# Second layer's experts: slots that know their pair, results scattered unit by unit to a table of pairs and loaded plainly

### What is the reference?

```python
logits = x_tokens @ router_w + router_b
vals, idx = jax.lax.top_k(jax.nn.softmax(logits, axis=-1), 2)
vals = vals / (jnp.sum(vals, axis=-1, keepdims=True) + 1e-09)
idx_flat, vals_flat = idx.reshape(NK), vals.reshape(NK)
oh_e = jax.nn.one_hot(idx_flat, E)
pos = (jnp.cumsum(oh_e, axis=0) * oh_e).sum(axis=1) - 1
within = (pos < C)
pos_c = jnp.clip(pos, 0, C - 1)
x_pair = x_tokens[token_ids] * within[:, None]
expert_inputs = jnp.zeros((E, C, d)).at[idx_flat, pos_c].add(x_pair)
expert_outputs = jax.vmap(_mlp)(expert_inputs, w_gate, w_up, w_down)   # silu(h @ wg) * (h @ wu) @ wd
gathered = expert_outputs[idx_flat, pos_c] * (vals_flat * within)[:, None]
return x + _mlp(x, sw_gate, sw_up, sw_down) + gathered.reshape(N, K, d).sum(axis=1)
```

### Which lines change?

Each row in `expert_rows` grows from 128 to 130 numbers. Number 128 is the row of the token's first pair in a table of pairs (two rows for each token), less 8192; number 129 is the code of its second expert. After a unit's rows are loaded, VectorE works out from these two where each slot's result belongs: the row of its pair, or, for an empty slot, a row of its own behind the table. GpSimd scatters the unit's result there, tile by tile, from four buffers instead of two. When all are sent, SyncE loads the table to SBUF in eight plain loads of 512 KB. The indices for reading, the stores by slots and the gathers are gone. The table of pairs is cleared in the second stage, by eight DMAs, and the clearing of the longer rows is split into 20.

```diff
+    cols["home"] = 2 * TILES * p[:, None] + 2 * np.arange(TILES)[None] - 2 * TILES * P
+    cols["slot_no"] = P * np.arange(80)[None] + p[:, None]
...
+ROW = P + 2
...
+    pair_rows = ys[0:2 * TILES * P].rearrange("(p t n) d -> p t n d", t=TILES, n=2)
...
+    def buffer_sent(eng, n):
+
+        if n >= 4:
+            eng.wait_ge(sent_home[n % 4].sem, sent_home[n % 4].at(sent[n % 4][n]))
...
             if n >= 4:
                 sp.wait_ge(turned.sem, turned.at(n - 3))
-            sp.dma_start(a["rows"][:, n % 4, 0:m * P].rearrange("p (j d) -> p j d", d=P),
+                sp.wait_ge(homes_ready.sem, homes_ready.at(n - 3))
+            sp.dma_start(a["rows"][:, n % 4, 0:m * ROW].rearrange("p (j d) -> p j d", d=ROW),
                          xs[j * P:(j + m) * P].rearrange("(j p) d -> p j d", p=P)).then_inc(in_slots[n % 4].sem, 16)
...
-        for u in range(groups, groups + 3):
+        for u in range(groups, NU):
             load(u)
-        for u in range(groups, NU):
-            if u + 3 < NU:
-                load(u + 3)
-            store(u)
...
+        all_sent(sp)
+        y_read(sp, groups - 1)
+        for g in range(groups):
+            sp.dma_start(gathered[:, 4 * g:4 * g + 4], pair_rows[:, 4 * g:4 * g + 4]).then_inc(came[g].sem, 16)
...
-        for t in range(TILES):
-            for n in range(2):
-                pool.indirect_dma_start(gathered[:, t, n, :], None, ys, bass.IndirectOffsetOnAxis(ap=get_no[:, n, t:t + 1], axis=0)
-                                        ).then_inc(came[t // 4].sem, 16)
+        pool.wait_ge(k.homes_cleared, 16 * (2 * TILES * P // 1024))
+        for u in range(groups, NU):
+            n, (e, j, m) = u - groups, units[u]
+            pool.wait_ge(homes_ready.sem, homes_ready.at(n + 1))
+            y_read(pool, u)
+            for i in range(m):
+                at = 3 * (n % 4) + i
+                pool.indirect_dma_start(ys, bass.IndirectOffsetOnAxis(ap=home_at[:, at:at + 1], axis=0),
+                                        a["y"][:, n % 4, i * P:(i + 1) * P], None).then_inc(sent_home[n % 4].sem, 16)
...
+            dve.tensor_copy(a["xn"][:, CT * c:CT * c + CT, P + 1], code[:, 1, :])
...
-            link(dve.tensor_scalar(read, pos, float(C - 1), None, ALU.min))
-            dve.scalar_tensor_tensor(a["slot"], a["code"], -float(C), a["pos"], ALU.mult, ALU.add)
-            link(dve.scalar_tensor_tensor(a["read"], a["code"], -float(C), a["read"], ALU.mult, ALU.add))
+            link(dve.scalar_tensor_tensor(a["slot"], a["code"], -float(C), a["pos"], ALU.mult, ALU.add))
...
-            dve.tensor_scalar(get_no[:, :, cols], read, float(SLOTS), None, ALU.add)
...
+        def homes(u):
+
+            n, (e, j, m) = u - groups, units[u]
+            extra = a["rows"][:, n % 4, 0:m * ROW].rearrange("p (j d) -> p j d", d=ROW)
+            empty, home = a["empty"][:, 0:m], a["home"][:, 0:m]
+            dve.wait_ge(in_slots[n % 4].sem, in_slots[n % 4].at(16 * (n // 4 + 1)))
+            buffer_sent(dve, n)
+            if n:
+                dve.wait_ge(homes_ready.sem, homes_ready.at(n))
+            dve.scalar_tensor_tensor(empty, extra[:, :, P], 0.0, k.c("slot_no")[:, j:j + m], ALU.is_equal, ALU.mult)
+            link(dve.scalar_tensor_tensor(home, extra[:, :, P + 1], float(E - e), extra[:, :, P], ALU.is_equal, ALU.add))
+            link(dve.tensor_tensor(home, home, empty, ALU.add))
+            dve.tensor_scalar(home_at[:, 3 * (n % 4):3 * (n % 4) + m], home, float(2 * TILES * P), None, ALU.add
+                              ).then_inc(homes_ready.sem, 1)
...
             if u < NU:
                 hidden(u, 1)
+            if u + 1 < NU and not shared(u + 1):
+                homes(u + 1)
...
         def clear_expert_rows(sp):
-            for n in range(10):
...
+            for n in range(20):
...
+            for n in range(2 * TILES * P // 1024):
+                sp.dma_start(dram["expert_out"][1024 * n:1024 * (n + 1)].rearrange("(p j) d -> p (j d)", p=P),
+                             dram["ctx4"][TILES, :, 0:1024]).then_inc(k.homes_cleared, 16)
```

More of the change, by code:

```diff
@@ L2642, in routed_by_slots @@
     a = k.scratch({
-        "xn": [P, TILES, P], "xnT": [P, TILES, P], "rows": [P, 4, 3 * P], "xT": [P, 2, 3 * P], "gate": [P, 2, 512],
-        "h": [P, 4, 512], "y": [P, 2, 3 * P], "lg": [P, CT * E], "pr": [P, CT * E], "t": [P, 2 * CT * E], "oh": [P, 2 * CT * E],
+        "xn": [P, TILES, ROW], "xnT": [P, TILES, P], "rows": [P, 4, 3 * ROW], "xT": [P, 2, 3 * P], "gate": [P, 2, 512],
+        "h": [P, 4, 512], "y": [P, 4, 3 * P], "lg": [P, CT * E], "pr": [P, CT * E], "t": [P, 2 * CT * E], "oh": [P, 2 * CT * E],
         "sel": [P, CT * E], "carry": [P, E], "sum": [P, E], "stat": [P, CT, 6], "mv": [P, CT, 2], "ve": [P, CT], "rstd": [P, CT],
         "nm": [P, CT], "rs": [P, CT], "top": [P, 2 * CT], "code": [P, 2 * CT], "w": [P, 2 * CT], "pos": [P, 2 * CT],
-        "inside": [P, 2 * CT], "slot": [P, 2 * CT], "read": [P, 2 * CT], "weights": [P, 2 * TILES]})
-    put_at, get_at = k.sb("slots_written", [P, 2 * TILES], U32), k.sb("slots_read", [P, 2 * TILES], U32)
+        "inside": [P, 2 * CT], "slot": [P, 2 * CT], "weights": [P, 2 * TILES], "empty": [P, 3], "home": [P, 3]})
+    put_at, home_at = k.sb("slots_written", [P, 2 * TILES], U32), k.sb("rows_home", [P, 4 * 3], U32)
     gathered = k.area[:, 0:2 * TILES * P].rearrange("p (t n d) -> p t n d", t=TILES, n=2)
@@ L2656, in routed_by_slots @@
     tmp, oh = (a[n].rearrange("p (n t e) -> p n t e", n=2, e=E) for n in ("t", "oh"))
-    top, code, w, pos, inside, slot, read, weights, put_no, get_no = (
-        both(t) for t in (a["top"], a["code"], a["w"], a["pos"], a["inside"], a["slot"], a["read"], a["weights"],
-                          put_at[:, :], get_at[:, :]))
+    top, code, w, pos, inside, slot, weights, put_no = (
+        both(t) for t in (a["top"], a["code"], a["w"], a["pos"], a["inside"], a["slot"], a["weights"], put_at[:, :]))
+    pair_rows = ys[0:2 * TILES * P].rearrange("(p t n) d -> p t n d", t=TILES, n=2)
     backwards, pair_no = k.c("expert_backwards"), both(k.c("pair_no"))
@@ L2669, in routed_by_slots @@
     shared = lambda u: u < groups
-    STEPS = 27
-    link_sem = Once(k.sig("vector_step"), 1 + STEPS * CHUNKS + 3 * groups)
+    STEPS = 26
+    link_sem = Once(k.sig("vector_step"), 1 + STEPS * CHUNKS + 3 * groups + 2 * (NU - groups))
     var, pool_step, rstd = (Once(k.sig(n), CHUNKS) for n in ("ln_var_ready", "pool_ln_step", "ln_rstd_ready"))
@@ L2683, in routed_by_slots, with all_sent @@
     y_added, y_copied = Once(k.sig("y_read"), groups), Once(k.sig("y_copied"), NU - groups)
-    put_back = [Once(k.sig(f"expert_out_stored_{b}"), 16 * (NU - groups) // 2) for b in range(2)]
-    came = [Once(k.plain_sig(f"gathered_{g}"), 16 * 8) for g in range(groups)]
+    homes_ready = Once(k.sig("row_homes_ready"), NU - groups)
+    sent = [[16 * sum(units[groups + i][2] for i in range(b, n, 4)) for n in range(NU - groups + 1)] for b in range(4)]
+    sent_home = [Once(k.plain_sig(f"rows_sent_home_{b}"), sent[b][-1]) for b in range(4)]
+    came = [Once(k.plain_sig(f"pairs_loaded_{g}"), 16) for g in range(groups)]
+    def buffer_sent(eng, n):
+        if n >= 4:
+            eng.wait_ge(sent_home[n % 4].sem, sent_home[n % 4].at(sent[n % 4][n]))
+    def all_sent(eng):
+        for b in range(4):
+            eng.wait_ge(sent_home[b].sem, sent_home[b].at(sent[b][-1]))
     def y_read(eng, u):
@@ L2699, in load @@
                 sp.wait_ge(turned.sem, turned.at(n - 3))
-            sp.dma_start(a["rows"][:, n % 4, 0:m * P].rearrange("p (j d) -> p j d", d=P),
+                sp.wait_ge(homes_ready.sem, homes_ready.at(n - 3))
+            sp.dma_start(a["rows"][:, n % 4, 0:m * ROW].rearrange("p (j d) -> p j d", d=ROW),
                          xs[j * P:(j + m) * P].rearrange("(j p) d -> p j d", p=P)).then_inc(in_slots[n % 4].sem, 16)
[L2703 to L2707, removed]
         sp.wait_ge(scattered.sem, scattered.at(16 * 2 * TILES))
-        for u in range(groups, groups + 3):
+        for u in range(groups, NU):
             load(u)
-        for u in range(groups, NU):
-            if u + 3 < NU:
-                load(u + 3)
-            store(u)
-        for b in range(2):
-            sp.wait_ge(put_back[b].sem, put_back[b].at(put_back[b].n))
+        all_sent(sp)
+        y_read(sp, groups - 1)
+        for g in range(groups):
+            sp.dma_start(gathered[:, 4 * g:4 * g + 4], pair_rows[:, 4 * g:4 * g + 4]).then_inc(came[g].sem, 16)
     def pool(pool):
@@ L2733, in pool @@
         root(0)
-        pool.wait_ge(k.rows_cleared, 160)
+        pool.wait_ge(k.rows_cleared, 320)
         for c in range(CHUNKS):
@@ L2754, in turn_x @@
             for j in range(4):
-                mm = pe.transpose(XT[g % 2][:, j * P:(j + 1) * P], a["xn"][:, 4 * g + j, :], k.c("ident"))
+                mm = pe.transpose(XT[g % 2][:, j * P:(j + 1) * P], a["xn"][:, 4 * g + j, 0:P], k.c("ident"))
```

(32 more changed lines are left out.)

### Where does the old version spend its time?

One profiled execution on the slowest core, in us unless ns is written; L12 is line 12 of the kernel. 1 busy time (PEld: TensorE's weight loads), 2 busy tenths in 40 slices (PEclk: granted clock), 3 DMA queues, 4 the chain that ended last, 5 costly groups with the idle time before them and its releaser, 6 DMA issues.

```text
span 5167.2 us, 141323 instructions
## 1 busy us (share of the span) xinstructions
PE 4622.0 (89%) x50169; PEld 3665.1 (71%) x50169; DVE 3170.0 (61%) x9513; ACT 2153.5 (42%) x5339; POOL 1854.0 (36%) x2796
## 2 busy tenths in 40 slices
PE   6999999989999999895929999777999998988999
PEld 4777777779957777674717777665577777876776
DVE  5777777756546666465426665774466657874443
ACT  2444444422224444341305555342255555543333
POOL 3555555511013333345053443880034434430000
PEclk9999999999989999996969999898899998988999
DMA  1000000040001000000221110002211100006665
GB/s 71 18 18 18 18 17 18 18 140 2 1 17 31 31 29 29 1 0 30 76 55 34 33 33 25 0 0 55 57 34 33 33 25 1 0 0 128 142 145 133
DMA packets 112438, 199.72 MB, mean 39 GB/s; under 512 B 13315, under 2 KB 54659, under 8 KB 111259
## 3 DMA queue, kind: packets, MB, share of 16 engines
q1 hardware_dynamic: 108147, 188.67, 14.1%
q0 software_dynamic: 4096, 8.40, 0.6%
HBM read 183.29 MB, written 18.97 MB: 39 GB/s over the span
## 4 chain that ended last, share of the span: by engine, by line
PE 75%; DVE 9%; issue 6%; ACT 4%; POOL 4%; DMA 1%; POOLq 1%; DVEq 0%; ACTq 0%; SPq 0%
PE psum_banks L561 6%; PE psum_banks L3099 6%; PE psum_banks L3108 5%; PE psum_banks L566 5%; PE psum_banks L626 4%; PE psum_banks L670 4%; PE psum_banks L677 3%; PE psum_banks L1646 3%; PE psum_banks L630 3%; PE psum_banks L1681 2%; PE psum_banks L2127 2%; PE psum_banks L2794 2%; PE psum_banks L1622 2%; ACT scratch L1764 1%; PE psum_banks L2114 1%
## 5 line engine op out<-in xcount | busy, mean ns | idle before, releaser
L793 DVE TENSOR_REDUCE scratch<-psum_banks 128x2 f32<-128x514 f32 x768 | 531.6, 692 | 402.0 <-PE psum_banks L561 397.9
L712 ACT ACTIVATE scratch<-psum_banks 128x512 f32<-128x512 f32 x768 | 458.7, 597 | 490.6 <-PE psum_banks L571 478.1
L566 PE MATMUL psum_banks<-scratch 32*128 32x128 f32 x6144 | 637.8, 309 | 8.1 <-ACT scratch L712 6.1
L561 PE MATMUL psum_banks<-scratch 32*128 32x257 f32 x3072 | 571.8, 437 | 50.8 <-DVE scratch L794 50.8
L566 PEld LDWEIGHTS psum_banks<-scratch 32*128 32x128 f32 x6144 | 475.2, 185 | 17.3 <-ACT scratch L712 8.6
L3108 PEld LDWEIGHTS psum_banks<-w_L_ffn_down,scratch 128*128 128x128 f32 (+1 forms) x2560 | 335.8, 193 | 156.3 <-issue 127.3
L561 PEld LDWEIGHTS psum_banks<-scratch 32*128 32x128 f32 x3072 | 253.7, 187 | 270.9 <-issue 172.2
L3099 PE MATMUL psum_banks<-scratch,w_L_ffn_up 128*128 128x512 f32 (+1 forms) x752 | 383.7, 605 | 7.5 <-DVE scratch L3286 7.5
L3286 DVE TENSOR_TENSOR scratch<-scratch 128x512 f32<-128x512 f32 x304 | 210.3, 692 | 267.6 <-ACT scratch L3152 233.3
L3152 ACT ACTIVATE scratch<-psum_banks 128x512 f32<-128x512 f32 x320 | 190.8, 597 | 432.2 <-PE psum_banks L3099 430.9
L3108 PE MATMUL psum_banks<-w_L_ffn_down,scratch 128*128 128x128 f32 (+1 forms) x2560 | 343.0, 278 | 9.6 <-DVE scratch L3286 9.6
(11 more groups left out here) (496 smaller groups left out, 12238.8 us busy)
## 6 DMA issues: line engine op xcount, KB each, us to landing
scratch<-route_T SPq DMA_DIRECT2D x136, 512.0 KB, 7.2
scratch<-in_ctx SPq DMA_DIRECT2D x99, 514.0 KB, 3.6
scratch<-in_ctx_rows SPq DMA_DIRECT2D x130, 128.0 KB, 2.1
scratch<-route_T SPq DMA_DIRECT2D x8, 1024.0 KB, 9.0
expert_rows<-in_ctx SPq DMA_DIRECT2D x10, 512.0 KB, 16.3
scratch<-expert_rows SPq DMA_DIRECT2D x16, 192.0 KB, 2.7
expert_out<-scratch SPq DMA_DIRECT2D x16, 192.0 KB, 2.1
w_L_ffn_up<-in_L_ffn_up SPq DMA_DIRECT2D x1, 2992.0 KB
```

What stands on the lines that cost most here:

```text
L561: return pe.matmul(S[:, g % 2, :], qbd[q, t.odd, (s // 2) * P:(s // 2 + 1) * P], kT_of[q, t.odd, s // 2, :], start=True, stop=True)
L566: return pe.matmul(W[:, g % 2, c * P:(c + 1) * P], kT_of[q, t.odd, b, c * P:(c + 1) * P], qbd[q, t.odd, b * P:(b + 1) * P], start=True, st ...
L712: act.activation(pT[:, b % 2, 2 * h:2 * h + 2].rearrange("p t c q -> p t (c q)"), W, ACT.Exp).then_inc(exp_ready.sem, 1)
L793: dve.tensor_reduce(parts[:, r.t.odd, 2 * h:2 * h + 2, 0, b], S, X_AXIS, ALU.max, negate=True)
```

### How fast was the old version?

| what | value |
|---|---|
| time, median of 3 (lowest to highest) | 5175.02 us (5172.45 to 5175.79) |
| profiled execution, its span | 5168.97 us, 5167.2 us |
| busy TensorE, VectorE, ScalarE, GpSimd | 4622.0, 3170.0, 2153.5, 1854.0 us |
| scatter of rows to slots, issue to landing | 64 DMAs, median 2.2 us |
| load of a unit's rows, three tiles, issue to landing | 16 DMAs of 192 KB, median 2.7 us |
| gather of results, issue to landing | 64 DMAs, median 2.5 us |
| clearing of `expert_rows`, in the second stage | 10 DMAs of 512 KB |

### What was predicted before the run?

TensorE bounds the experts, then a gather tail of 87.6 us. Scatters to about 2603, load 17 us and about 4 us more start the next stage near 2624 instead of 2686; with routing 62 to 63 less: 5113 us, range 5104 to 5128.

### Did it help?

New time over old: 0.9892, so faster.

With the change the kernel took 5119.82 us (median of 4, 5117.59 to 5124.98) against 5174.02 us (5172.45 to 5175.79) in the same comparison: a ratio of 0.9892, 95% interval 0.9879 to 0.9904. It is faster by 54.2 us, and by 50 to 63 us by the interval of the ratio. The profiled execution of after is its slowest one, 5124.98 us (span 5123.1 us); in the spans of the two profiles the difference is 44.1 us.

The account below looks back on a forecast made before the run.

Parts of the forecast that it names:

- The main cause: Tail after the experts: 64 GpSimd gathers between last store and next stage's first load, 87.6 us on the path, removed.
- That GpSimd keeps up beside TensorE: Experts' stretch: five scatters cost 6.3 us on GpSimd against 7.09 us per pair of units on TensorE, little to spare.
- The feared case: Experts: scatters over 2.1 us each beside VectorE fill four buffers, hold back TensorE; about 5185 us; chance of slower 0.03.
- That finding the homes is hidden: Experts: four tiny VectorE steps per unit, about 0.9 us with waits, in VectorE's idle time; TensorE not to notice.
- The last scatters: New tail: last unit's two scatters, 2.5 us, and some 2 us to land, bring 2598.5 to about 2603.
- The load and the additions: Tail: plain load of 4.19 MB at 280 GB/s, 17 us with latency; last additions and stage's end about 4.
- Routing: Routing ahead of the experts: loses a few short VectorE steps, about 1 us.
- The wider clearing: Clearing of the longer rows and the second clearing: claimed to lie off the path.

### Why was the prediction right, and which of its terms were off?

The forecast was 5113 us, 62 to 63 us less, with a range of 5104 to 5128; measured were 5119.82 us and 54.2 us less. The direction and the mechanism were right, some terms were mis-sized, and one part of the tail had the wrong limit.

**The main cause.** Before, GpSimd issued 64 gathers one after the other, 1.25 us apart, in a tail in which only VectorE's additions ran beside them: from ScalarE's last copy of results to the next stage's first load lay 87.6 us. With the change the same stretch is 30.1 us. With the scatters kept and only the fetching put back to 64 gathers, the kernel took 5182.55 us against 5180.35 before: without that part there is no gain at all. With the stores by slots kept and only the gathers replaced by eight plain loads (which leaves the placing of the rows out), it took 5114.61 us. The movement of the data was not the limit: in the stretch of the gathers the DMA engines were busy for 0.20 of the time, the gathers ran 1.25 us apart in a regular order as well, and loading the table in pieces of 1 KB instead of 4 KB left the time at 5119.22 us. The Trainium skill, "DMA: Bandwidth & Descriptors", section "Anatomy of one DMA — SWDGE (gpsimd) path", puts the fixed cost of one such DMA at about 2 us, mostly for its completion. The median landings of 2.2 to 2.5 us here agree with it. With 64 in a row the tail went by the 1.25 us between issues, and only the landing of the last of each group was waited for.

**That GpSimd keeps up beside TensorE: right.** Five scatters were put at 6.3 us against 7.09 us for a pair of units. A scatter cost 0.959 us and 0.33 us of issue, a pair of units still took 7.09 us, and GpSimd waited 13 times for results. The feared case, scatters of over 2.1 us beside a working VectorE, did not come. It was also priced too high: 80 scatters of 2.1 us from 2492 us on, 2 us of landing and 17 us of load end at 2679 us and not past the 2686 of before, so 5185 us would have taken about 2.3 us for each. The Trainium skill, "DMA: Bandwidth & Descriptors", section "SWDGE vs HWDGE vs iDMA", says that GpSimd writes its descriptors to memory out of which VectorE can lock it in some of its modes. The 80 scatters home show nothing of it, with 953 to 969 ns for each beside VectorE at 60 of 113 us; in which mode VectorE's instructions ran, the trace doesn't tell.

**That finding the homes is hidden: right.** The four small steps for each unit took VectorE 16 us more in the stretch, 0.50 us for each of 32 units without their waits, and TensorE was busy for 112.4 of 113 us.

**The last scatters: too small, by 2.7 us.** The prediction let only the last unit's two scatters stand after the end of the matmuls, 4.5 us with their landing. At the end of the experts ScalarE's copies of the last two units come 0.9 us apart, so five scatters were left, and from the last copy to the last landing it took 7.2 us. Against the kernel with stores by slots and plain loads the load came out 5.5 us later.

**The load and the additions: the wrong limit, and nearly the right sum by luck.** The prediction let 4.19 MB at 280 GB/s take 17 us with latency, and 4 us for the last additions and the stage's end. In fact the first of the eight pieces came 3.8 us after its issue, and then VectorE's 64 additions ran for 18.8 us without a gap. Before, they had been hidden between the gathers; the forecast left all but the last of them hidden behind the load, which was faster than they are. 22.9 us were measured where 21 had been put, because a load counted too long stood in for additions counted too short.

**Routing: right.** About 1 us was forecast; within the stage VectorE's last row numbers for the scatters to the experts come 1.3 us earlier, and its last product of the experts 1.34 us earlier.

So the stage went from 336.3 to 277.4 us, 58.9 us less, where 62 to 63 were forecast: the tail fell from 87.6 to 30.1 us, and the shorter routing brought 1.3. The measured 54.2 us are 4.7 us fewer than the 58.9, and the 95% interval, 50 to 63 us, holds both. In the comparisons of three variants with the same scatters and load (the table laid out by tiles; 150 and 290 extra transposes on TensorE in the tail) the medians lay 61.1, 59.4 and 55.0 us under those of before, around the 58.9 of the stage. Outside the stage executions differ by more than the 4.7 us: the part behind it, the same work in every kernel here, took 2481.1 to 2488.0 us in eight profiles. Whether a shorter tail itself costs some of it is open: the three profiles with gathers have 2481.1 to 2484.3 there, the five without 2483.2 to 2488.0. Part of that is the granted clock: two executions of the kernel before ran the next stage's start at 0.50 for 14 and for over 42 us, which put the second 11.7 us behind at that place, though only 3.6 us at the end of that layer. That the missing 4.7 us are this spread is likely, and not shown; the 290 transposes, which kept TensorE at work to the end of the tail, didn't hold the clock over the barrier.

The wider clearing of the two tables in DRAM shows no cost: from the start of the second stage to that of the third it took 351.9 us before, and 351.8, 351.8, 351.7 and 351.7 us in the four variants that have it; in the profile of the changed kernel itself it took 356.8 us, with the 4.9 us more lost at the stage's start, at half clock and before the clearing is issued. The second stage started at 1069.2 to 1073.7 us in the five kernels that load 56 KB more of constants ahead of it, and at 1067.9 to 1071.2 in the three profiles without them, so a cost of a microsecond or two there is not ruled out.

### What carries over to other kernels?

Indirect DMAs that stand in a row in a tail cost their spacing on the issuing engine, here 1.25 us each; put them where that engine is idle and another one sets the pace, and leave for the end a plain load, which needs no per-row work. Look, too, at what the old wait had hidden: work that ran in the gaps of the gathers (here 18.8 us of additions) comes into the open when they go. Count the drain of a pipeline (the work that is still queued when its slowest engine has finished) by all that is left, five scatters here, and not by its last unit of two alone, and read a change to one stage from that stage's own length, which repeated within 0.6 us here in kernels with the same tail, where executions of one kernel in one comparison differed by up to 14 us (5174.49 to 5188.78).

### What did the runs show of the hardware?

In the kernel whose tail was filled with 290 extra transposes, TensorE worked for 32 us without a break at the upper level of its clock (granted 1.00, 2.4 GHz) and then had no work for 5.5 us; in a window of 32 us behind that gap it was granted 0.50 (1.2 GHz), although it was busy for 27 of them. In one execution of the kernel before, the next stage started with 42 us at 0.50, with TensorE busy for 37; in another it took 14 us at 0.50, busy for 12.4, and was 11.7 us ahead at the same load of that stage. How long the lower level lasts at a stage's start differs between executions of one program.

Indirect DMAs of 128 rows of 512 bytes held GpSimd for 0.94 to 0.96 us each in the median and came 1.25 to 1.27 us apart when nothing else was waited for: gathers in the order of the tokens' slots, gathers in a regular order, and scatters beside a working VectorE alike.

The plain load of 512 KB pieces ran at 413 to 419 GB/s from 2616 to 2624 us in the tail of the changed kernel, with the DMA engines full, against the 280 GB/s that the busy share of the experts' stretch had suggested.
